# Value products by block of keys, one TensorE wait per semaphore value, a zero fill on GpSimd, later weight splits, Silu in the second half, new work orders

### Which function is being tuned?

```python
sa, ca, ga, sb, cb, gb = mod(silu(c) @ wmod)            # six vectors of 128
ga = (2 * (ga >= 0) - 1) * max(abs(ga), 0.25)           # gb likewise
h = layernorm(x) * (1 + ca) + sa
q, k = gelu(rope(h @ wqr + bqr)), gelu(rope(h @ wkr + bkr))     # 16 heads of 8
v = gelu(h @ wkv + bkv) @ wv + bv
x = x + ga * ((softmax(causal(q @ k.T / sqrt(8))) @ v) @ wo + bo)
h = layernorm(x) * (1 + cb) + sb
scores = sigmoid(h @ gate_w.T)                          # 16 experts, the 8 of highest score + bias
combine = chosen scores / their sum * 2.826
y = sum over experts of combine[e] * ((silu(h @ wg[e].T) * (h @ wu[e].T)) @ wd[e].T)
y = y + the same form for one shared expert, unweighted
x = x + gb * y
```

### What was edited?

- `attend` takes one block of 256 keys in place of one tile of 128: 12 visits in place of 24, with the same products.
- TensorE skips a wait for a semaphore value that it has already waited for.
- Half of the zero fill of `k_stack` moves from VectorE to GpSimd; the first `hT` moves from VectorE to ScalarE.
- Five GpSimd operations for the gates become three, and ScalarE does two more.
- `low_weights` and `gated_weights` wait until all low parts of queries and keys are made.
- Experts of the second half use Silu on ScalarE in place of Tanh and one VectorE operation, after a table load; the factor 2 between the forms is carried by the weights (`FORM`).
- `th`, `ye` and `hid` have three buffers in place of two, laid in `probs[0]`.
- `work_orders` has new durations, priorities and earliest starts, 95 ns for a switch of TensorE to or from value products, and warm fills from 250 ns.

```diff
+BUFFERS = 3
+FORM = (1.0, 2.0)
-        th, ye = qk[:, 0, :].rearrange("p (a c) -> p a c", a=2), qk[:, 1, :].rearrange("p (a c) -> p a c", a=2)
-        hid = rot[:, 1, :, 0:HT]
+        late = probs[0].rearrange("p a c w -> p (a c w)")[:, 0:3 * BUFFERS * HT].rearrange("p (m n c) -> p m n c", m=3, n=BUFFERS)
+        th, ye, hid = late[:, 0], late[:, 1], late[:, 2]
...
             pool.memset(mcol[:, :, :, :].bitcast(F32), 0.0).then_inc(pool_zero, 1)
+            for g in range(2, QUADS):
+                pool.memset(k_stack[:, g, :, HT:S].bitcast(F32), 0.0).then_inc(pool_zero, 1)
...
+            def gate_signs():
+                pool.wait_ge(act_gates, 2)
+                pool.tensor_scalar(sign[:, :, :], gates[:, :, :], 0.0, None, ALU.is_ge).then_inc(pool_signs, 1)
+                pool.tensor_scalar(size[:, :, :], size[:, :, :], 0.25, None, ALU.max).then_inc(pool_signs, 1)
             def make_gates():
-                pool.wait_ge(act_gates, 2)
-                pool.tensor_scalar(sign[:, :, :], gates[:, :, :], 0.0, 2.0, ALU.is_ge, ALU.mult).then_inc(pool_gates, 1)
-                pool.tensor_scalar(size[:, :, :], size[:, :, :], 0.25, None, ALU.max).then_inc(pool_gates, 1)
-                pool.tensor_scalar(sign[:, :, :], sign[:, :, :], -1.0, None, ALU.add).then_inc(pool_gates, 1)
+                pool.wait_ge(act_signs, 2)
                 pool.tensor_tensor(gates[:, :, :], sign[:, :, :], size[:, :, :], ALU.mult).then_inc(pool_gates, 1)
-                pool.tensor_scalar(gates[:, 1, :], gates[:, 1, :], 0.5, None, ALU.mult).then_inc(pool_gates, 1)
...
             def low_weights(j):
+                pool.wait_ge(dve_lo, 2 * HALVES)
                 pool.wait_ge(act_whi, j + 1)
...
             def gated_weights(j):
+                pool.wait_ge(dve_lo, 2 * HALVES)
                 pool.wait_ge(wd_loaded, 16)
...
+            def gate_signs():
+                act.wait_ge(pool_signs, 1)
+                for k, scale in enumerate((2.0, 1.0)):
+                    act.activation(sign[:, k, :], sign[:, k, :], ACT.Copy, scale=scale, bias=-0.5 * scale).then_inc(act_signs, 1)
...
-            def tanh_of(n):
+            def gate(n):
                 act.wait_ge(pe_gu, n + 1)
-                if n >= 2:
-                    act.wait_ge(dve_hid, n - 1)
-                act.activation(th[:, n % 2, :], bank("gate_up", n)[:, 0:HT], ACT.Tanh, scale=0.5).then_inc(act_th, 1)
+                if n >= BUFFERS:
+                    act.wait_ge(dve_hid, n - BUFFERS + 1)
+                if n < NF:
+                    act.activation(th[:, n % BUFFERS, :], src, ACT.Tanh, scale=0.5).then_inc(act_th, 1)
+                else:
+                    act.activation(th[:, n % BUFFERS, :], src, ACT.Silu).then_inc(act_th, 1)
...
-            for g in range(0, QUADS, 2):
-                v.memset(k_stack[:, g:g + 2, :, HT:S].bitcast(F32), 0.0).then_inc(dve_zero, 1)
+            v.memset(k_stack[:, 0:2, :, HT:S].bitcast(F32), 0.0).then_inc(dve_zero, 1)
...
             def hidden(n):
-                if n >= 2:
-                    dve.wait_ge(pe_down, n - 1)
-                dve.wait_ge(dve_p, n + 1)
+                if n >= BUFFERS:
+                    dve.wait_ge(pe_down, n - BUFFERS + 1)
+                if n < NF:
+                    dve.wait_ge(dve_p, n + 1)
+                dve.wait_ge(act_th, n + 1)
...
+            def wait(semaphore, n):
+                if reached.get(id(semaphore), 0) < n:
+                    reached[id(semaphore)] = n
+                    pe.wait_ge(semaphore, n)
...
-            def attend(h, g, j):
+            def attend(h, g, b):
                 gp, r = divmod(g, 2)
...
-                q0 = max(P * j - HT * h, 0)
                 dst = bank("attend", h, 0, 0)
-                for c in range(LANES):
-                    last = mm(dst[LANE * c:LANE * (c + 1), HT * gp + q0:HT * (gp + 1)], vpad[:, j, LANES * g + c, :],
+                for j in (2 * b, 2 * b + 1):
+                    q0 = max(P * j - HT * h, 0)
+                    for c in range(LANES):
+                        last = mm(dst[LANE * c:LANE * (c + 1), HT * gp + q0:HT * (gp + 1)], vpad[:, j, LANES * g + c, :],
...
+SWITCH = 95
...
-        hT = add(*(("dve", 420), ("act", 480))[h], ("hT", h), xT, empties=xT)
+        hT = add("act", 480, ("hT", h), xT, empties=xT)
...
-        split.append(add("pool", 1760, ("low_weights", j), split[-1]))
-    gated = [add("pool", 1760, ("gated_weights", j), gate, at=17000) for j in range(len(PIECES))]
+        split.append(add("pool", 1760, ("low_weights", j), split[-1], ("dve", ("lo", 1, 1))))
+    gated = [add("pool", 1760, ("gated_weights", j), gate, ("dve", ("lo", 1, 1)), at=20000) for j in range(len(PIECES))]
...
-                    ns = (430, 640, 450, 560)[t]
+                    ns = (460, 740, 530, 650)[t]
...
-            for j in range(HN * (h + 1)):
-                ns = 293 if j == HN * (h + 1) - 1 else 506
-                attended[h, g] = add("pe", ns, ("attend", h, g, j), *(exps[j // 2, p] for p in range(PAIRS)), valued[0], valued[h],
+            for b in range(BLOCKS[h]):
+                attended[h, g] = add("pe", 940 if b < h else 710, ("attend", h, g, b), *(exps[b, p] for p in range(PAIRS)), valued[b],
...
-        gate_up = add("pe", 680, ("gate_up", n), ready[h], *split[4 * (e // PIECE):][:4], takes=1)
+        gate_up = add("pe", 740, ("gate_up", n), ready[h], *split[4 * (e // PIECE):][:4], takes=1)
...
-        if eng == "pe" and at - free[eng] > 300 and ("attend", 1, 0, 0) not in orders[eng]:
+        if eng == "pe" and at - free[eng] > 250 and ("attend", 1, 0, 0) not in orders[eng]:
```

More of the change, by code:

```diff
@@ L373, in _ @@
                     rotated(*step[1:])
+                elif step[0] == "signs":
+                    gate_signs()
                 elif step[0] == "gates":
@@ L518, in _ @@
                     route(step[1])
-                elif step[0] == "tanh":
-                    tanh_of(step[1])
+                elif step[0] == "silu_table":
+                    act.activation(idle[:, :], cs_cols[:, 0:1], ACT.Silu)
+                elif step[0] == "gate":
+                    gate(step[1])
                 elif step[0] == "weigh":
@@ L698, in combine @@
                 chose_settle()
-                chose(v.scalar_tensor_tensor(out=comb[:, ns, :], in0=chosen[:, ns, :], scalar=ROUTE_SCALE,
+                chose(v.scalar_tensor_tensor(out=comb[:, ns, :], in0=chosen[:, ns, :], scalar=ROUTE_SCALE * FORM[h],
                                              in1=rtotal[:, ns].rearrange("p (n a) -> p n a", a=1).broadcast_to([P, HN, NE]),
@@ L781, in free_banks @@
                     if tile[0] != "warm":
-                        pe.wait_ge(*emptied(tile))
-            pe.wait_ge(dve_warm, 1)
+                        wait(*emptied(tile))
+            wait(dve_warm, 1)
             keep_warm(11, banks[:, 6, :])
-            pe.wait_ge(act_cs, 1)
-            pe.wait_ge(first_loaded, 16)
+            wait(act_cs, 1)
+            wait(first_loaded, 16)
             for m in range(2):
@@ L909, in output @@
             def output(h):
-                pe.wait_ge(pool_wo, 2)
-                pe.wait_ge(act_oT, h + 1)
+                wait(pool_wo, 2)
+                wait(act_oT, h + 1)
                 for t in range(HN):
@@ L1019 @@
     epilogue=("xs", "back", "norm", "oT", "wo", "x1", "root", "normed2", "h2T", "h2parts"),
-    route=("routes", "scores", "highest", "combine"), experts=("gate_up", "tanh", "gated", "hidden", "down"),
+    route=("routes", "scores", "highest", "combine"), experts=("gate_up", "gate", "gated", "hidden", "down"),
     setup=("stats", "normed", "xT", "hT", "proj", "rot", "add", "gelu", "lo")).items() for step in steps}
@@ L1056, in work_orders @@
         xT = add("pe", 500, ("xT", h), at, takes=1)
-        hT = add(*(("dve", 420), ("act", 480))[h], ("hT", h), xT, empties=xT)
+        hT = add("act", 480, ("hT", h), xT, empties=xT)
         if h == 0:
             first_hT = hT
-        proj = [add("pe", 440, ("proj", h, k), hT, takes=1, at=6500) for k in range(4)]
-        rot = [add("dve", 340, ("rot", h, k), proj[k], empties=proj[k], at=(7000, 8000)[h]) for k in range(4)]
+        proj = [add("pe", 440, ("proj", h, k), hT, takes=1, at=7700) for k in range(4)]
+        rot = [add("dve", 400, ("rot", h, k), proj[k], empties=proj[k], at=(6500, 9500)[h]) for k in range(4)]
         low = []
@@ L1068, in work_orders @@
             low.append(add("dve", 420, ("lo", h, t), at))
-        kv = add("pe", 480, ("kv", h), hT, takes=1, at=6500)
+        kv = add("pe", 520, ("kv", h), hT, takes=1, at=7700)
         ckv = add("act", 330, ("ckv", h), kv, empties=kv)
@@ L1072, in work_orders @@
         for g in range(QUADS):
-            pe_q = add("pe", 230, ("queries", h, g), low[0], takes=1)
+            pe_q = add("pe", 245, ("queries", h, g), low[0], takes=1)
             queried[h, g] = add("act", 280, ("queries", h, g), pe_q, empties=pe_q)
```

(49 more changed lines are left out.)

136 lines of the change are left out of this document (66 added, 70 removed).

### Where does the old version spend its time?

The page is one execution under the profiler, slowest core; times in us unless marked ns, Lnnn a source line. Parts: engine busy times, 40 slices in busy tenths (PEclk is TensorE's granted clock), DMA queues, the critical chain, the costliest instruction groups (busy, mean ns, idle before and its releaser), DMA issues.

```text
span 126.7 us, 2733 instructions; the slowest of 8 cores (124.5 to 126.7 us)
## 1 busy us (share of the span) xinstructions
PE 113.3 (89%) x871; PEld 87.5 (69%) x873; DVE 91.3 (72%) x224; ACT 76.6 (61%) x176; POOL 69.8 (55%) x120
## 2 busy tenths in 40 slices
PE   6926989938989999999999999999999989999960
PEld 2414576526766666676667567999889979999960
DVE  5878869689777378866956818878884995756841
ACT  3700270486967443575757883677788868778860
POOL 7620098995996997832232322346456446476560
PEclk9997699995599999999999999999999999999999
DMA  3999991000007000000000000000000001000001
GB/s 69 206 270 313 330 338 55 5 0 0 0 3 154 12 5 3 0 0 5 0 0 5 0 0 5 0 0 3 0 0 5 0 3 41 0 5 0 0 0 41
DMA packets 3288, 5.94 MB, mean 47 GB/s; under 512 B 299, under 2 KB 2636, under 8 KB 2892
## 3 DMA queue, kind: packets, MB, share of 16 engines
q1 hardware_dynamic: 2860, 5.39, 15.2%
q10 hardware_dynamic: 416, 0.39, 1.0%
HBM read 5.00 MB, written 0.26 MB: 42 GB/s over the span
## 4 chain that ended last, share of the span: by engine, by line
PE 61%; DVE 16%; POOL 7%; DMA 6%; issue 4%; ACT 2%; SPq 1%; DVEq 0%; POOLq 0%; ACTq 0%
PE banks L874 11%; PE banks L951 10%; PE banks L889 9%; PE banks L852 8%; DMA xt<-in_x 6%; PE banks L941 4%; PE banks L943 4%; PE banks L942 4%; DVE rot L712 4%; DVE qk L705 3%; PE banks L802 3%; PE banks L855 2%; DVE qk_lo L610 2%; PE banks L776 2%; POOL vpad L296 1%
## 5 line engine op out<-in xcount | busy, mean ns | idle before, releaser
L369 POOL TENSOR_TENSOR xt<-xt,qk 128x256 f32<-128x256 f32 x33 | 24.2, 733 | 22.5 <-ACT qk L489 16.7
L644 DVE TENSOR_REDUCE mx<-banks 128x2 f32<-128x768 f32 (+3 forms) x24 | 24.9, 1042 | 8.7 <-PE banks L855 8.0
L447 ACT ACTIVATE probs<-banks 128x768 f32<-128x768 f32 (+1 forms) x24 | 20.9, 883 | 13.3 <-PE banks L874 11.2
L951 PE MATMUL banks<-wd_raw,rot 128*128 128x128 f32 x136 | 21.5, 281 | 2.3 <-DVE rot L712 1.9
L489 ACT ACTIVATE qk<-banks,comb 128x128 f32<-128x128 f32 x62 | 19.4, 365 | 3.9 <-PE banks L951 2.6
L951 PEld LDWEIGHTS banks<-wd_raw,rot 128*128 128x128 f32 x136 | 17.9, 190 | 3.9 <-DVE rot L712 1.5
L358 POOL TENSOR_SCALAR_AFFINE_SELECT probs<-probs 128x256 f32<-128x256 f32 x32 | 12.2, 409 | 12.0 <-ACT probs L447 11.9
L705 DVE SCALAR_TENSOR_TENSOR qk<-qk,banks 128x256 f32<-128x256 f32 x34 | 14.1, 416 | 5.4 <-ACT qk L474 5.3
L474 ACT ACTIVATE qk<-banks 128x256 f32<-128x256 f32 x34 | 13.1, 386 | 6.6 <-PE banks L943 4.5
L874 PEld LDWEIGHTS banks<-qm_stack,k_stack 128*128 128x128 f32 x96 | 13.4, 195 | 5.5 <-issue 4.4
L874 PE MATMUL banks<-qm_stack,k_stack 128*128 128x256 f32 (+1 forms) x96 | 16.8, 302 | 0.3 <-DVE rot L623 0.3
(11 more groups left out here) (134 smaller groups left out, 222.0 us busy)
## 6 DMA issues: line engine op xcount, KB each, us to landing
wg_raw<-in_wg SPq DMA_DIRECT2D x1, 1088.0 KB, 10.7
wu_raw<-in_wu SPq DMA_DIRECT2D x1, 1088.0 KB, 12.8
wd_raw<-in_wd SPq DMA_DIRECT2D x1, 1088.0 KB, 14.8
k_stack<-rot SPq DMA_DIRECT2D x4, 128.0 KB, 2.6
proj_sb<-in_proj SPq DMA_DIRECT2D x1, 277.0 KB, 5.0
xt<-in_x SPq DMA_DIRECT2D x2, 128.0 KB, 5.5
trig_sb<-in_trig ACTq DMA_DIRECT2D x1, 256.0 KB, 6.2
trig_sb<-in_trig SPq DMA_DIRECT2D x1, 256.0 KB, 7.5
```

The source lines that it names most:

```text
L369: pool.tensor_tensor(y, y, ye[:, n % 2, :], ALU.add).then_inc(pool_sum, 1)
L447: act.activation(probs[h][:, g % 2, 2 * p:2 * p + 2, 512 * b:512 * b + width], two_banks("col", h, g, b, p)[:, :, 0:width], ACT.Exp, scale ...
L644: v.tensor_reduce(mx_of, src, AX.X, ALU.max).then_inc(dve_rows, 1)
L951: last = mm(bank("down", n)[:, P * t:P * (t + 1)], hid[:, n % 2, P * t:P * (t + 1)], wd_gb[:, n % NF, :], start=True, stop=True)
```

### How fast was the old version?

| what | value |
|---|---|
| time, median of 3 runs | 129.15 us (129.06 to 129.18) |
| the profiled execution's own time | 128.39 us |
| its span on the slowest core (core 4) | 126.7 us |
| spans of the eight cores | 124.5 to 126.7 us |
| mean granted TensorE clock, by core | 0.952 to 0.985 |
| busy: TensorE | 113.3 us (89%) |
| busy: VectorE, ScalarE, GpSimd | 91.3, 76.6, 69.8 us |
| the chain that ended last, by engine | TensorE 61%, VectorE 16%, GpSimd 7%, DMA 6%, issue 4% |

### Did it help?

New time over old: 0.936, so faster.

| | before | changed |
|---|---|---|
| time, median (all runs of each) | 129.11 us | 121.1 us |
| ratio to before | 1 | 0.936, 95% interval 0.9309 to 0.9411 |
| profiled execution, time; span of the slowest core | 128.39; 126.7 us | 120.58; 118.5 us |
| spans of the eight cores | 124.5 to 126.7 us | 116.4 to 118.5 us |
| mean granted TensorE clock, by core | 0.952 to 0.985 | 0.985 to 1.000 |

In some executions of any of these kernels the cores of a die show a lower clock and the time is longer; such runs are in the medians and not in the ratios.

A forecast was written before the change was run, and what follows sets the result against it. TensorE was taken to bound the kernel from 40 us to the end. Savings of 1.3 + 1.5 + 2.0 + 0.3 = 5.1 us gave 124.1 us, stated as 124.6 us, range 121.8 to 127.9 us.

The forecast's parts named there:

- part of this only moves TensorE work into slots that are now idle or warm. I take 2.0 us: Start: late weights return 3.0 us of VectorE time and fewer GpSimd gate operations free rotated sums; 2.0 us taken off.
- orders and the granted clock can lose some of it: Whole kernel: part of the 5.1 us saving may be lost, so 124.6 us was said in place of 124.1 us.
- Expert part: Expert stretch: TensorE idles 2.3 us, mostly for the hidden value; Silu and the third buffer take 1.5 us off.
- Value products: Value products: 21 separate visits become 12, each merge saving about 0.15 us, 1.3 us in all.
- Start: Start of the kernel: the zero fill and the first hT were taken to save 0.3 us.
- Skipped waits: TensorE: the waits skipped were already satisfied, so nothing was counted for them.
- The way to the other side: Late GpSimd weight work delays attention masks and maxima or the first experts' weights: 130.2 us; chance of slower 0.08.

### Why the prediction missed on the low side

The change was forecast to save 5.1 us by its sum, given as 124.6 us with a range from 121.8 us; it came out at 121.1 us. The direction was right. Three of the terms were mis-sized, one had the wrong sign, and a piece of the mechanism, the granted clock, was left out of the sum.

The main cause of the measured gain is the late weight work, that is, GpSimd's weight operations waiting for VectorE's low parts: without it the changed kernel takes 125.2 us, so it is worth 4.4 of the 8 us there (put alone into the kernel before it gave 1.7 us). The prediction saw its first half. A large GpSimd operation on the weights stretched VectorE's low parts of queries and keys (1.96 us in place of 0.43 us) and TensorE waited for them. On the slowest core of the kernel before:
```profile
25.64 1.82 POOL L340 TENSOR_TENSOR wd_raw<-wd_raw,gates 128x768 f32<-128x768 f32 x1
27.88 0.36 PE L834 MATMUL banks<-qk_hi,sel 128*128 128x256 f32 x1 [2.13 <-DVE qk_lo L610]
```
The Trainium skill, on its page "SBUF — State Buffer", section "Who interferes with whom", says that a VectorE instruction with two SBUF inputs contends with a GpSimd instruction that reads SBUF. This case's traces agree: the stretched low part, which reads two SBUF tensors, ended at 27.73 us, when the weight operation that had begun at 25.64 us was just over (27.46 us), and with the weight operation behind them two such low parts took 0.75 us.

The failed step is "part of this only moves TensorE work into slots that are now idle or warm. I take 2.0 us". It priced the wait and not what came after. The clock of 0.74 between 30 and 40 us stood in the prediction as a description of the stretch and as a risk ("orders and the granted clock can lose some of it"), never as a thing that the change could give back. After the wait, TensorE's clock was at its lower level for about five to ten us: 0.50 between 30 and 35 us on the slowest core of before, and again when the late weight work was taken out of the changed kernel, where all eight cores lost clock between 25 and 40 us. With it, no core lost any there.
```profile
core 4: us, PE busy (x) PEld busy (x) DVE busy (x) ACT busy (x) POOL busy (x), PEclk, DMA share, GB/s
25.00:30.00 5.00, 2.60 (x14) 1.89 (x12) 4.22 (x3) 4.34 (x10) 4.79 (x5) 0.85 0.00 0
30.00:35.00 5.00, 4.70 (x18) 3.63 (x19) 4.30 (x6) 3.96 (x8) 3.56 (x4) 0.50 0.00 0
```
These lines are of the kernel before. The fall did not follow each time: core 0 of the kernel before waited 2.14 us for its low part and kept 1.00 from 25 to 40 us, while the other seven lost clock. The page "TensorE: Matmul & The Clock Gate" of the Trainium skill, section "HAM oscillation — how this bites in real kernels", describes waits for transfers between groups of products, after which the engine begins again at the half rate. Here, with the late weight work taken out, the wait was one of 1.48 us for a VectorE operation, and the rows agree on what follows it, with 0.50 and 0.51 in the ten us behind the wait.

How much the clock made can be estimated roughly by multiplying each core's span by its mean clock. This takes all of a span as TensorE's work; the values are averages over cores.

| | span | at full clock | lost to the clock |
|---|---|---|---|
| before | 125.7 us | 121.6 us | 4.1 us |
| before, late weight work alone | 123.8 us | 122.3 us | 1.5 us |
| changed | 117.8 us | 116.6 us | 1.2 us |
| changed, late weight work undone | 122.1 us | 116.6 us | 5.5 us |
| changed, start as before | 117.3 us | 117.1 us | 0.2 us |
| changed, Tanh in the second half | 120.4 us | 119.2 us | 1.2 us |

By this estimate the late weight work gains nearly all of its 4.4 us as clock, and about 3 of the whole 8 us are clock. The other 5 us are close to the sum of 5.1 us, but that is luck, as its terms don't match the runs one by one. Not all of the clock came back by the late weight work: six of the eight cores of before also lost clock around 10 to 15 us (0.66 to 0.83), and no core of the changed kernel did, with either start. With late weight work alone this fall was still there on seven cores; what removed it was not isolated.

Expert part: the term was 1.5 us for Silu and the third buffer together; Silu alone measured 3.5 us by the ratios (2.5 us by the cores' spans), with the changed kernel's order of steps, which was made for it. The step that failed took TensorE's idle time in that stretch, 2.3 us, for all that the chain could cost. Waits behind a product in flight don't show as idle: a pair of consecutive down products took 1.4 us with Tanh and 1.05 us with Silu, with no idle time noted between. From its start to the next product a single expert's down product took 0.36 us, a pair 0.81 us with Silu, and a pair of before 1.14 us:
```profile
109.50 1.38 PE L951 MATMUL banks<-wd_raw,rot 128*128 128x128 f32 x8
110.64 0.36 PE L941 MATMUL banks<-qk_hi,wg_hi 128*128 128x256 f32 x1
```
Read that way, such a pair had 0.3 to 0.4 us of waiting in it, and there are three of them, so about 1 us more could have been priced in advance. What the third buffer is worth by itself was not tried.

Value products: 1.3 us were taken for nine merged visits. Alone in the kernel before, block visits measured 0.8 us (0.0 to 1.5 us), and 0.12 us of TensorE's time for each run saved against the 0.15 us assumed. The size of one merge was right, and that of the term somewhat too large. The new order goes further than the prediction supposed, to seven runs, by making them follow each other: the value products took 11.5 us of TensorE's time before, 10.4 us by block, and 9.7 us in the changed kernel. What these further 0.7 us give in the end was not separated from the rest of the new order, since breaking the runs up also delayed the value products and cost 9.6 us.

Start: 0.3 us were taken for the zero fill and the first `hT`. The first projection did come 2.2 us earlier on the slowest cores, at 8.68 us, and about 1 us of that is the start's, as it comes at 9.77 us in the changed kernel with the old start. Yet that kernel takes 119.5 us, 1.5 us less than with the new one. Where the clock stays up the new start helps a little (117.1 against 117.4 us on average); but with it three cores fell to a mean clock of 0.66 to 0.73 between 20 and 25 us, and with the old start none did.

Skipped waits: nothing was counted, and nothing was measured (121.2 us and the same ratio with them back). The way to the other side, weight work on GpSimd that holds up masks and maxima, is in the changed kernel's trace only as a TensorE wait of 0.4 us for one mask, and its gate and up products waited for no weights.

Taken one by one from the changed kernel, late weights (4.4 us) and Silu (3.5 us) make 7.9 us, and the start costs 1.5 us; value blocks gave 0.8 us in the kernel before. These needn't add up: the late weight work gave only 1.7 us in the old orders, where other waits took the place of the one it removed. How much the new order gives by itself stays open, as no run isolated the priorities.

### What carries over to other kernels?

Look at the granted clock of the stretch after each wait of TensorE: half the clock for ten us costs more than the wait of 1.5 us ahead of it, and shortening such a wait can be worth the sum of both. Look at all cores, since one can keep its clock where seven lose it. Read waiting between products from start to next start and compare it with the same product elsewhere, since modelled ends hide it. An operation that isn't urgent on GpSimd should begin after a short critical one on VectorE that reads two SBUF tensors. And put an early start to the test by itself: here a start about 1 us earlier made the kernel slower.

### What did the runs show of the hardware that was not expected?

- In one execution of one program, cores differ in clock: with the new start, TensorE was busy for 3.19 us between 15 and 20 us on cores 2 and 5 alike, and core 2 then ran at 0.66 and core 5 at 1.00 until 25 us. The kernel's time is that of the unlucky core.
- The two stretched low parts that follow GpSimd's weight operations took 2.52 us for 0.75 us of work, TensorE waited 1.48 us for the second, and the kernel became 4.4 us longer: the fall of the clock behind the wait cost more than the wait. Yet one core of the kernel before waited 2.14 us in the same place and lost no clock.
- TensorE waits that are already satisfied, several ahead of most groups of products, cost nothing that can be measured (ratio 0.936 with and without; 117.1 us on average for the cores at full clock, with and without).
